# Expert layers that gather fp32 rows and scatter finished rows, a gate from a transposed x, and projections spread over the attention pairs

**Profile.** How to read it: one execution, slowest core, us unless ns; L and a number is a source line. 1 busy time by engine, 2 the same in 40 slices (tenths; PEclk the granted TensorE clock), 3 DMA queues, 4 the chain that set the end, 5 groups by cost and what they waited for, 6 DMA issues and landing times.

```text
span 1164.8 us, 18784 instructions; the slowest of 8 cores (1139.1 to 1164.8 us)
## 1 busy us (share of the span) xinstructions
PE 806.5 (69%) x5301; PEld 503.7 (43%) x5382; DVE 575.8 (49%) x1029; ACT 449.3 (39%) x750; POOL 369.4 (32%) x334
## 2 busy tenths in 40 slices
PE   6954579219507977787777887777877667608886
PEld 6954545104203444454344554445444444404343
DVE  3311423001134867877757777767765555142222
ACT  3522223001122233656555565555655455102221
POOL 1100045100276776534345323230220000125663
PEclk9999999659856989999779998999986666559998
DMA  6699144999755323565465454211119400166761
GB/s 185 152 191 226 47 115 137 171 172 183 181 128 149 103 88 103 136 116 136 118 154 145 119 127 118 65 46 47 46 46 298 190 28 25 67 239 199 229 201 38
DMA packets 48320, 153.27 MB, mean 132 GB/s; under 512 B 8411, under 2 KB 16475, under 8 KB 43616
## 3 DMA queue, kind: packets, MB, share of 16 engines
q0 software_dynamic: 20864, 74.38, 30.6%
q1 hardware_dynamic: 27360, 77.68, 19.8%
HBM read 161.10 MB, written 62.13 MB: 192 GB/s over the span
## 4 chain that ended last, share of the span: by engine, by line
PE 39%; DMA 17%; DVE 17%; issue 12%; ACT 5%; another core or an unknown queue 4%; POOL 3%; DVEq 1%; POOLq 1%; ACTq 0%; SPq 0%
PE big L383 11%; PE p_d L547 8%; DVE mxn L816 5%; DVE p_s L813 4%; DMA xr<-x 4%; ACT pp L1018 4%; DMA x<-x1b 3%; PE pg L401 3%; PE p_a L587 3%; PE p_d L524 3%; DVE raw L866 3%; DMA wy<-wyb 2%; PE p_d L533 2%; PE p_s L478 2%
## 5 line engine op out<-in xcount | busy, mean ns | idle before, releaser
L1018 ACT ACTIVATE pp<-p_s,mxn 128x384 bf16<-128x384 f32 x256 | 134.7, 577 | 199.2 <-DVE mxn L816 199.2
L1193 POOL TENSOR_TENSOR t<-raw,rc 128x512 bf16<-128x512 bf16 (+1 forms) x80 | 85.4, 1072 | 185.0 <-ACT raw L1038 180.4
L383 PE MATMUL big<-w,xTs 128*128 x388 | 94.2, 389 | 51.4 <-DMA w<-wexp 46.8
L816 DVE TENSOR_REDUCE mxn<-p_s 128x2 f32<-128x768 f32 x128 | 122.6, 958 | 13.9 <-DVE p_s L813 0.9
L813 DVE TENSOR_TENSOR p_s<-p_s,msk 128x512 f32<-128x512 f32 x128 | 89.1, 696 | 58.8 <-PE p_s L478 58.1
L1026 ACT COPY pT<-p_t 128x768 bf16<-128x768 bf16 x128 | 103.2, 806 | 32.6 <-PE p_t L490 31.1
L478 PE MATMUL p_s<-kk,qq 64*128 64x384 bf16 (+2 forms) x288 | 47.9, 341 | 84.3 <-ACT pp L1018 84.3
L383 PE MATMUL big<-w,xT 128*128 x357 | 85.3, 389 | 1.7 <-DVE ob L951 1.0
L383 PEld LDWEIGHTS big<-w,xTs 128*128 128x128 bf16 x400 | 38.9, 100 | 96.7 <-issue 60.2
L547 PE MATMUL p_d<-xnT,wk 128*128 128x512 bf16 (+1 forms) x306 | 76.8, 399 | 4.2 <-ACT xnT L1048 1.7
L524 PE MATMUL p_d<-wo,oT 128*128 128x512 bf16 x240 | 69.4, 437 | 9.6 <-ACT oT L1055 8.7
(11 more groups left out here) (134 smaller groups left out, 1408.9 us busy)
## 6 DMA issues: line engine op xcount, KB each, us to landing
w<-wexp POOLq DMA_DIRECT2D x16, 1024.0 KB, 35.5
wexp_bf<-wexp POOLq DMA_DIRECT2D x16, 1024.0 KB, 9.6
w<-wexp_bf SPq DMA_DIRECT2D x16, 1024.0 KB, 14.5
xr<-x SPq DMA_DIRECT2D x18, 512.0 KB, 10.7
lx<-x SPq DMA_DIRECT2D x18, 512.0 KB, 7.3
x1b<-lx SPq DMA_DIRECT2D x18, 512.0 KB, 4.0
x<-x1b SPq DMA_DIRECT2D x16, 512.0 KB, 4.6
t<-x SPq DMA_DIRECT2D x16, 512.0 KB, 3.6
```

The lines of the kernel that those rows point to most:

```text
L383: mm = t.matmul(dst, lhsT, w_k[p][k][:, bass.ds(v, 512)], start=k == 0, stop=k == KC - 1)
L816: v.tensor_reduce(mxn[:, 2 * (j % 2):2 * (j % 2) + 2], p_s[:].rearrange("p (h c) -> p h c", h=2)[:, :, 0:384], AX.X, ALU.max, negate=True) ...
L1018: s.activation(pp[j % 2][:, h * 384:(h + 1) * 384], p_s[:, h * 512: h * 512 + 384], AF.Exp, bias=mxn[:, i:i + 1]).then_inc(s_ex, 1)
L1193: g.tensor_tensor(t1[i % 3][:, 0:m * 128], raw[i % 4][:, 0:m * 128], rc[c % 2][:, 0:m * 128], ALU.mult).then_inc(s_t1, 1)
```

**Old kernel.**

| what | before |
|---|---|
| time, median of 3 runs (lowest to highest) | 1171.89 us (1162.65 to 1181.05) |
| the profiled execution: time, span of its slowest core | 1166.41 us, 1164.8 us |
| spans of the 8 cores | 1139.1 to 1164.8 us |
| busy: PE, DVE, ACT, POOL | 806.5, 575.8, 449.3, 369.4 us |
| chain of waits: PE, DMA, DVE, issue | 39%, 17%, 17%, 12% |

**Reference program.**

```python
def _L0_ffn_ref(x, gate_w, expert_w):
    scores = jnp.einsum('bsh,eh->bse', x, gate_w)
    chosen = jnp.argmax(scores, axis=-1)
    onehot = jax.nn.one_hot(chosen, gate_w.shape[0], dtype=x.dtype)
    expert_out = jnp.einsum('bsh,efh->bsef', x, expert_w)
    return x + jnp.einsum('bsef,bse->bsf', expert_out, onehot)

x = x + 0.5 * _L0_ffn_ref(_layernorm(x, axis=-1), L0_ffn_gate_w, L0_ffn_expert_w)
x = x + _L0_attn_ref(_layernorm(x, axis=-1), L0_attn_Wqkv, L0_attn_Wout, L0_attn_bout)
x = x + 0.5 * _L0_ffn_ref(_layernorm(x, axis=-1), L0_ffn_gate_w, L0_ffn_expert_w)
```

**Modification.**

- The gate reads a second copy of x from the host, transposed and in 5 groups of up to 512 tokens (`xt`); one fp32 product per group gives 8 x 512 scores, which are then turned back. The transposes, norms and bf16 stores of the gate stage go.
- Both expert layers become `slots(f)`: a slot gathers fp32 rows of x, takes statistics and norm there, is transposed and multiplied; GpSimd scales the fp32 rows in place, VectorE adds 0.5 times the product to them, and the rows are scattered to DRAM (x1 after the first layer, the output after the second).
- In the first layer 7 slots run the first half of the weights alone, then their second halves; all later slots run both halves together. The loads of the second half of the weights stand between the gathers.
- Attention loads x1 as it is. Prologue slots go from 44 to 12; projections are placed by when they are due, at most one per slot in most slots and two at the start and at the end. q is projected only for the 16 own tiles.
- wq, wk and wv load in column halves: wv after the last product of the first layer, wk and wq after the barrier. Norm, statistics and residual of the second layer leave the attention stage.

In the diff, the loop with `row_stats` is VectorE's and the one with `gather` GpSimd's.

```diff
-CHUNKS = [(0, 4), (4, 2), (6, 4), (10, 4), (14, 4)]
+HEAD = 7
+XR, XTR = 12, 9
+SEQ = [[(s, 0) for s in range(HEAD)] + [(s, 1) for s in range(HEAD)]
+       + [(s, p) for s in range(HEAD, NSL[0]) for p in range(2)],
+       [(s, p) for s in range(NSL[1]) for p in range(2)]]
+GROUPS = [(0, 4), (4, 4), (8, 4), (12, 4), (16, 2)]
+CHUNKS = [(0, 4), (4, 4), (8, 4), (12, 4), (16, 2)]
+QRANGE = [(1, 3), (4, 4), (8, 4), (12, 4), (16, 1)]
-MAIN0 = 44
+MAIN0 = 12
...
+for _i in range(8):
+    DENSE[_i] = [("v", _i // 2, _i % 2)]
+    DENSE[8 + _i] = [("k", 0, _i), ("q", 0, _i)]
...
+    while any(y[0] == "wo" for y in DENSE.get(_u, [])) or len(DENSE.get(_u, [])) >= (
+            2 if _u < MAIN0 + 10 or _u >= MAIN0 + 100 else 1):
+        _u += 1
...
+        t.wait_ge(s_con, 2)
+        for g, (t0, m) in enumerate(GROUPS):
+            t.wait_ge(s_xg[g % 3], 16 * (g // 3 + 1))
...
+                mm = t.matmul(big[0:NE, (g % 4) * 512:(g % 4) * 512 + m * 128],
+                              gwc[:, k * NE:(k + 1) * NE],
+                              xtg[g % 3][:, k * 512:k * 512 + m * 128],
+                              start=k == 0, stop=k == KC - 1)
...
+            for n, (s, p) in enumerate(SEQ[f]):
+                if p == 0:
+                    row_stats(s + 4)
+                    row_shifts(s + 3)
+                    v.wait_ge(s_t, SL[f] + s + 1)
+                v.wait_ge(s_mm, HS[f] + n + 1)
+                half = xs[s % XR][:, p * 512:(p + 1) * 512]
+                v.scalar_tensor_tensor(half, big[:, (n % 4) * 512:(n % 4 + 1) * 512], 0.5, half,
+                                       ALU.mult, ALU.add).then_inc(s_ep, 1)
...
+            for s in range(NSL[f]):
+                want = 0 if f == 0 and s < HEAD else s - 1
+                for _ in range(2):
+                    if done < want:
+                        scatter(done)
+                        done += 1
+                gather(s + 5)
+                if late:
+                    load_w0(*late.pop(0))
+                scale_rows(s)
+            for s in range(done, NSL[f]):
+                scatter(s)
...
+        g.wait_ge(s_xg[1], 16)
         for k in range(KC):
             load_w0(0, k)
+        load_w0(1, 0)
+        g.wait_ge(s_gm, len(GROUPS))
+        load_w0(1, 1)
+        clear(0)
+        slots(0, [(1, k) for k in range(2, KC)])
+        g.wait_ge(s_mm, HS[1])
...
+        for h in range(2):
+            load_qkv(wv, 2048, h, s_wv[h])
+        for s in range(XR):
+            g.wait_ge(s_sct[s], stores_of(NSL[0], XR, s) * 16)
         g.drain().then_inc(s_bar, 1)
         g.wait_ge(s_bar, nb_all)
...
         rope_table(0)
+        for h in range(2):
+            load_qkv(wk, 1024, h, s_wk[h])
+            load_qkv(wq, 0, h, s_wq[h])
...
-            if u in norm2_at:
-                norm2(norm2_at[u])
-            if u in resid2_at:
-                resid2(resid2_at[u])
+            if u in bias_at:
+                add_bias(bias_at[u])
```

More of the change, by code:

```diff
@@ L62 @@
[L62 to L72, removed]
+        DENSE[wout_slot(_n) + _h] = [("wo", _n, _h)]
@@ new lines, in due @@
+def due(key):
+    kind, a, b = key
+    if kind == "v":
+        return 8 * (a - 2) - 1
+    t0 = (CHUNKS if kind == "k" else QRANGE)[a][0]
+    return 8 * (t0 - (2 if kind == "k" else 1)) + b - 4
+_u = MAIN0 + 4
+for _x in sorted([("k", c, d) for c in range(1, 5) for d in range(8)]
+                 + [("q", c, d) for c in range(1, 5) for d in range(8)]
+                 + [("v", t, h) for t in range(4, 18) for h in range(2)],
+                 key=lambda x: (due(x), x)):
+    while any(y[0] == "wo" for y in DENSE.get(_u, [])) or len(DENSE.get(_u, [])) >= (
+            2 if _u < MAIN0 + 10 or _u >= MAIN0 + 100 else 1):
+        _u += 1
+    assert _u <= MAIN0 + due(_x), (_u - MAIN0, _x, due(_x))
+    DENSE.setdefault(_u, []).append(_x)
@@ L75 @@
+D_ORD = {}
+for _u in sorted(DENSE):
+    for _x in DENSE[_u]:
+        D_ORD[_x] = len(D_ORD)
 ROPE = {}
 for _u in sorted(DENSE):
[L77 to L83, removed]
+    for _x in DENSE[_u]:
+        if _x[0] in "kq":
+            ROPE.setdefault(_u + 1, []).append(_x)
+R_ORD = {}
+for _u in sorted(ROPE):
+    for _x in ROPE[_u]:
+        R_ORD[_x] = len(R_ORD)
@@ L84, with span_of @@
+def span_of(key):
+    return (CHUNKS if key[0] == "k" else QRANGE)[key[1]]
+LN_AT = [-4, -3, -2, -1, 2, 4, 6, 8] + [MAIN0 + s for s in (8, 13, 18, 23, 30, 37, 45, 53, 66, 76)]
 LN_SLOT = {u: t for t, u in enumerate(LN_AT)}
@@ L101, with chunk_of @@
 for _u in range(0, END):
-    if _u in ROPE:
-        AX_ORD[ROPE[_u]] = len(AX_ORD)
+    for _x in ROPE.get(_u, []):
+        AX_ORD[_x] = len(AX_ORD)
     if _u in GT_SLOT:
         AX_ORD[GT_SLOT[_u]] = len(AX_ORD)
-LN_BUF = [t % 4 if t < 10 else t % 2 for t in range(18)]
-LN_USE = [LN_BUF[:t].count(LN_BUF[t]) for t in range(18)]
+def chunk_of(key):
+    return {"k": key[1], "q": key[1], "v": CHUNK_OF[key[1]], "wo": -1}[key[0]]
 def ring_parts(t0, n, ring):
@@ L132, in build_program @@
     out_d = nc.dram_tensor("out", [OWN, D], F32, kind="ExternalOutput").ap()
[L133 to L137, removed]
+    x1_d = nc.dram_tensor("x1", [T, D], F32, kind="Internal").ap()
+    x2_d = nc.dram_tensor("x2d", [OWN, D], F32, kind="Internal").ap()
     wbf_d = nc.dram_tensor("wexp_bf", [2, KC, 128, NE * 512], BF16, kind="Internal").ap()
@@ L235, in build_program @@
     w_at = [[A0 + p * 65536 + k * 8192 for k in range(KC)] for p in range(2)]
[L237 to L244, removed]
+    xs = [at(f"xs{i}", 131072 + i * 4096, [128, D], F32) for i in range(XR)]
+    xTs = [at(f"xTs{i}", 180224 + i * 2048, [128, D], BF16) for i in range(XTR)]
+    xn = [at(f"xn{i}", 198656 + i * 2048, [128, D], BF16) for i in range(2)]
+    xtg = [at(f"xtg{i}", 131072 + i * 16384, [128, KC * 512], F32) for i in range(3)]
+    scg = [at(f"scg{i}", 192512 + i * 2048, [128, 512], F32) for i in range(2)]
+    ones_f = at("ones_f", 196608, [128, 128], F32)
+    stage_c = at("stage_c", 197120, [128, 256], F32)
+    so = 180224
     oh = at("oh", so, [128, 144], BF16)
@@ L274, in build_program @@
     t1 = [at(f"t1_{i}", 90112 + i * 1024, [128, 512], BF16) for i in range(3)]
[L275 to L287, removed]
+    kk = at("kk", 93184, [128, KC * 1536], BF16)
+    vv = at("vv", 117760, [128, 10 * 16 * 65], BF16)
+    qq = at("qq", 138560, [128, KC * 1024], BF16)
+    wo = at("wo", 154944, [128, KC * D], BF16)
+    lb = [at(f"lb{i}", 171328 + i * 2048, [128, D], BF16) for i in range(2)]
+    pp = [at(f"pp{i}", 175424 + i * 1536, [128, 768], BF16) for i in range(2)]
+    pT = [at(f"pT{i}", 178496 + i * 1536, [128, 768], BF16) for i in range(2)]
+    oo = at("oo", 181568, [128, D], BF16)
+    oT = at("oT", 183616, [128, D], BF16)
+    x2T = [at(f"x2T{i}", 185664 + i * 2048, [128, 512], F32) for i in range(2)]
+    msk = at("msk", 189760, [128, 3 * 384], BF16)
+    bout = at("bout", 192064, [128, D], F32)
+    x2 = [at(f"x2_{i}", 196160 + i * 4096, [128, D], F32) for i in range(2)]
     top = [204352]
@@ L349, in dense_ready, with rows_moved @@
         return s_df[n % 2], n // 2 + 1
-    def ln_uses(b):
-        return LN_BUF.count(b)
     def stores_of(total, n, i):
         return (total - i + n - 1) // n
+    def rows_moved(f, s):
+        return (f * stores_of(NSL[0], XR, s % XR) + s // XR + 1) * 16
+    SL = [0, NSL[0]]
+    HS = [0, 2 * NSL[0]]
     def tensor_program(t):
@@ L386, in expert_matmul, with slots, turn @@
             return mm
+        def slots(f):
+            t.wait_ge(s_idx, f + 1)
+            regs = [t.alloc_register(f"e{f}_{s}") for s in range(NSL[f])]
+            t.reg_load(regs, eof[0:1, 0:NSL[f]])
+            vals = [expert(reg) for reg in regs]
+            def turn(s):
+                t.wait_ge(s_xn, SL[f] + s + 1)
+                if s >= 2:
+                    t.wait_ge(s_xta, SL[f] + s - 1)
+                for k in range(KC):
+                    mm = t.transpose(ptx[s % 2][:, k * 128:(k + 1) * 128],
+                                     xn[s % 2][:, k * 128:(k + 1) * 128], idb[:])
+                mm.then_inc(s_xt, 1)
+            turn(0)
+            first = [True, True]
+            for n, (s, p) in enumerate(SEQ[f]):
+                if p == 0 and s + 1 < NSL[f]:
+                    turn(s + 1)
+                if first[p]:
+                    first[p] = False
+                    if f == 0:
+                        t.wait_ge(s_w0[p], 16 * KC)
+                    else:
+                        t.wait_ge(s_w1, 16 * 2 * KC)
+                if p == 0:
+                    t.wait_ge(s_xta, SL[f] + s + 1)
+                if n >= 4:
+                    t.wait_ge(s_ep, HS[f] + n - 3)
+                for k in range(KC):
+                    mm = expert_matmul(vals[s][0], p, k, big[:, (n % 4) * 512:(n % 4 + 1) * 512],
+                                       xTs[s % XTR][:, k * 128:(k + 1) * 128])
+                mm.then_inc(s_mm, 1)
+            for v, twice in vals:
```

(202 more changed lines are left out.)

495 lines of the change are left out of this document (108 added, 387 removed).

**Outcome.** The kernel now needs 6.4% less time.

The changed kernel takes 1096.65 us (median of 4 runs, 1093.05 to 1098.42) against 1175.88 us for the kernel before on the same chip: ratio 0.9357, 95% interval 0.9267 to 0.9448. Some runs were in a slower state, with a lower clock on one die; the ratio and the medians given with the experiments leave these out. The profiled execution took 1096.94 us, its slowest core (core 1) spans 1095.4 us.

A forecast was written before the change was run, and what follows sets the result against it. Stage by stage: DMA bounds the first weights, GpSimd the slots, late wk and wq loads the prologue. 1171.9 - 35 - 85 + 25 + 5 gives about 1082, with fewer x-row stalls 1075 us, range 1030 to 1120.

The forecast's parts named there:

- The last 7 us of the sum: Whole kernel: some stalls on x rows should go too, taking the forecast from about 1082 to 1075 us.
- Step one: First expert layer: weights there at about 167 us instead of 259, then 18 slots at GpSimd's 5 us; 35 us gained.
- Step two: Prologue of attention: 143 us shrink to 55 to 60, bound by late wk and wq loads; 85 us gained.
- Step three: Attention pairs: projections moved in fill gaps, but the first ten pairs carry two each; 25 us lost.
- Step four: Last stage: same pace, with statistics and norm ahead of the first transpose; 5 us lost.
- The way to the other side: Expert slots: scatter, gather and scaling chain up to 7.5 us, 41 slots cost 100 us, about 1180; slower given 0.02.

**Why the prediction was right, and which of its terms were not.**

The prediction was 1075 us with a range of 1030 to 1120, and faster at 0.94; the kernel takes 1096.65 us where the kernel before takes 1175.88. Direction and range held. Of the four terms of the sum, all had the wrong size: two erred to the slow side (by 29 and 25 us), two to the fast side (by 55 and 20 us), and most of it cancelled. That the total came within 22 us is luck; that the kernel got faster, and mostly in the first layer and the prologue of attention, is not. The last 7 us of the sum, for fewer stalls on rows of x, no run shows by themselves.

**The main cause of the gain.** The first expert layer ends 64 us earlier, its last product at 245.3 instead of 309.7 us, because TensorE no longer waits there for the second half of the weights. The kernel before issued the first weight load at 45.0 us and the second half's only behind its 25 gathers, from 200 to 204 us, so TensorE stood for 46.8 us until 259 us. After, the loads go out between 21.9 and 93.1 us, the DMA engines are 94% busy or more in each stage until 158 us, and the second half is in use from 163 us, without a wait. The shorter gate is the other part: the first rows are gathered at 82.7 instead of 149.8 us, and TensorE starts on the slots at 115 instead of 154 us. Taking only the 46.8 us out of the trace before would end the layer at about 263 us, an estimate; the other 18 us come with the earlier rows. Three runs took a piece back: weights asked for 28 us later cost 16.6 us, the second half asked for behind the gathers cost 10.4 us, a gate 20 us longer, with 7 of the 16 loads 20 us later as well, cost 8.3 us. In each the layer still ends some 50 us or more before the old time, so no single piece carries the gain, and each stands in for part of the others: with the gate short, even loads behind the gathers go out by 122 us instead of 204. They were not tried together, so the 64 us are not divided among them.

**Step one, the weights all there at about 167 us, and 35 us gained.** The first part came out nearly: the DMA engines fall idle after about 152 us, and the second half is in use from 163 us. The pace of the 18 slots that follow was mis-sized, 5.0 us against 3.90, which makes 20 of the 29 us by which the term was too small; it was 64 us. The 5.0 was the whole last stage of the kernel before, 115 us over 23 slots, taken for GpSimd's pace. That stage held 9.5 us of TensorE's waits for gathered rows and 8 us behind the last product. The prediction's own figures for the new slot, two transfers of 1.02 us and a scaling of 1.22 us, add up to 3.3 us, and to 3.9 with the two gaps of about 0.3 us that the trace shows, not to 5. In the first layer TensorE is now busy for 86.77 of 87 us from 158 us on, and GpSimd keeps up.

**Step two, 85 us gained before the first scores.** It was 30. The prediction let the late loads of wk and wq bound this stretch, and named neither what VectorE waits for first nor the barrier. TensorE does 0.31 us of work from 245 to 317 us. VectorE waits until 310 us for the mask, 0.29 MB that the change had moved from the start of the program to behind the loads of wk and wq. With the mask put ahead of them, and nothing else, the kernel took 1070.19 us; with the wv loads moved behind the barrier as well, 1062.22 us. So these two places in one queue hold 34.4 us of the missing 55 (1096.65 less 1062.22). The rest stays open: in that last run the stretch still takes 77.7 us, of which TensorE waits 29.4 for the first normed tile and the 12 slots of projections, with their transposes, take 48.3. The Trainium skill (DMA: Bandwidth & Descriptors, "SWDGE vs HWDGE vs iDMA") says that only one software queue is allocated for what GpSimd issues. The trace agrees: the mask took 36.0 us to land behind the four half loads, and 11.2 us ahead of them.

**Step three, 25 us lost in attention.** It was 45, of which 34 lie in the first 24 pairs: 129.1 us after, 94.8 before. Two projections in a slot stretch the first eight pairs from 3.7 to 5.7 us each; with the projections taken out they took 3.7 us again. The other 11 us are 0.1 us more in each of the later pairs. Beside the pairs is still the cheaper place. With 32 projections (the 24 of the second chunk and the last 8 of the first) put ahead of the pairs, two to a slot, the kernel took 1141.72 us: the pairs gave back 34 us and the prologue cost 80 more. Beside the pairs, part of their time falls into what a pair spends on maxima and exponentials anyway.

**Step four, 5 us lost in the last stage.** It gained 20. From the first product to the last, the 23 slots take 92.9 instead of 106.1 us, 0.6 us less each; the other 7 us lie ahead of the first product and behind the last. The statistics and the norm ahead of the first transpose did not outweigh that. Rows asked for five slots ahead into 12 buffers, and not four ahead behind a scatter that waits, are the likely reason, since the waits for gathered rows between slots (9.5 us) are gone; no run changed this alone.

**The way to the other side**, scatter, gather and scaling chained up to 7.5 us per slot (a figure that no row gives), did not come: the round of one slot takes 3.90 us, and with scatters two slots behind, waits for VectorE's sums held only 6 of the 23 scatters of the last stage (15.0 us in all).

**What to carry to other kernels.**

Before a pace is taken from a stage (its time over its count), look at what the bounding engine waits for in it and at its start and end, and add up the single instructions beside it; here the wait row for gathered rows was there to read, and the figures for the new slot added up to 3.9 us, not 5. When loads are moved, write down each queue in order and ask of each engine's first wait where its transfer stands in it: a small load behind large ones is as late as they are. When a stage needs both its weights and its rows, taking back one of the two gains shows little of what they are worth together. Work that fits beside a latency chain is cheaper there than in a stretch of its own, but two users of one PSUM tile in a slot still wait for one another.

**What the runs showed of the hardware.**

A stop at GpSimd's drain grew with unrelated transfers issued ahead of it: 19.2 us with the two loads of wv (2 MB as landed) in front, 7.9 us without. Also, with the projections taken out of the first pairs, the granted clock in that stretch was 0.61 on average, with TensorE busy for 59 of 96 us, where the changed kernel's first pairs had 0.95 with 101 of 130 us; the pairs nevertheless took 3.7 to 4.3 us each, as before the change, where the clock was 0.96 over nearly the same pairs. So TensorE does not bound them there.
